# Vision tower on eight cores: the ScalarE and VectorE shares of a streamed table sum re-timed around the first attention

## The chip, the cores and the metric

The kernel runs on the 8 cores of one Trainium2 chip. Every core runs the same program on 8 of the 64 images, with its own copy of all weights; the cores do not talk to each other. The metric is the device time of the slowest core in microseconds. The profile is one execution, and its page and rows are those of the slowest core, core 4, where nothing else is said.

## The reference

The reference is a small vision tower: patch embedding, then four layers, each an attention-like part and a feed-forward part, with a layer norm ahead of each, on tokens of width 192 (38 per image, 304 per core). What matters here is the attention of layer 0:

```
xn = _layernorm(x, ln_w)
avg_wte = jnp.mean(wte, axis=0)                 # wte is 50257 x 192
Q = xn[:, None, :, :] * W_qk[None, :, None, :]  # 12 heads
attn = softmax(causal(Q @ Q.T / sqrt(192)))
Vv = xn[:, None, :, :] - avg_wte
out = (attn @ Vv) * (1 / arange(1, S + 1))[:, None]
out = out.reshape(B, S, 12 * 192) @ W_o.T
```

The rows of a softmax add up to one. So the average of the table leaves the attention as one constant row per token, scaled by 1/(position + 1): avg_wte times the sum of the output weights W_o over the 12 heads. The kernel uses that. The attention is computed without the average; beside it the 50257 x 192 table (38.6 MB) is streamed from HBM and summed; the product of the table sum with the head-summed output weights is added to the tokens afterwards.

## The kernel before, in words

**The table stream.** The table is laid out with 128 partitions and cut along its rows into 28 chunks, 0 to 27, each 128 x (3 x 896) float32, 1344 KB. The last one, 27, is loaded in three parts. A small tail of 61.5 KB is loaded apart. SyncE issues one transfer per chunk in order (`stream`, line 436) into five slots of SBUF, chunk n into slot n mod 5. Before it issues chunk n it waits until chunk n-5 has been summed, by a semaphore that counts how often the slot was freed. It is one queue: a chunk that can't be issued holds back all that follow. After chunk 27 come the constants of the later layers (`rest`, 1281 KB, and the int8 weights) and then, once chunk 23 is freed, the first expert's weights, the `late` constants and the other experts.

**Who sums a chunk.** The list `WTE_ON_DVE` says which chunks VectorE takes. It sums one with one `tensor_reduce` (line 484, in `table_dve`). ScalarE takes the others through `Table.take(pieces)` (line 463): a piece is one of a chunk's three columns of 896, summed by the accumulator of an activation. `take(n)` does the next n pieces of ScalarE's chunks in order, goes on to ScalarE's next chunk when one is done, waits for a chunk's transfer ahead of its first piece, and frees the slot behind its third. All engines run in order, so a piece whose chunk hasn't landed holds back whatever ScalarE has to do after it.

**Layer 0's attention** (`Tokens12`) works on four pairs of images, p = 0 to 3. For each pair: VectorE expands the keys (line 985), TensorE makes the scores (line 899), VectorE masks them and subtracts the maximum (lines 541 to 546), ScalarE takes the exponential (line 1065), VectorE normalises and splits the probabilities (lines 999 to 1011), TensorE turns them (line 918), ScalarE copies them out of PSUM (line 1115, here called the copy of pair p), and TensorE mixes them with the values (`mix`, line 928). ScalarE copies the values (line 1070) and the results of the mix (`take`, line 1080); the mix of a pair has four matmuls on two banks, so the last two wait for ScalarE's first two copies. Then `project` multiplies by the output weights (line 938): 96 matmuls for pairs 0 and 1, and 96 for pairs 2 and 3. TensorE's order at the end is project(0), mix of pair 3, project(1). ScalarE's order there is the copies of the mix of pair 2, table pieces, the output of project(0) (line 1087), the copies of the mix of pair 3, table pieces, the output of project(1).

VectorE puts chunk 4 ahead of the first scores, and one chunk behind the normalising of each pair 1, 2 and 3. Behind the attention it does `wo_dve` (lines 489 and 491: the sum of the output weights over the heads, and that of the table's tail), and then six chunks.

**The end of the stage.** When all three engines are through, they meet (`Stages.end`: each drains and waits for the others). VectorE adds the attention's result to the tokens (line 385), TensorE spreads the head-summed weights over the partitions (`wo_pe`, line 501, which waits for line 489), and VectorE copies them (`half_dve`, line 507). The engines meet again. Then ScalarE sums what is left of its chunks (`Table.rest`) and VectorE of its own (`off_dve`), chunk 27 is shared between them, VectorE adds up all partial sums (line 531), TensorE multiplies (line 515), and VectorE adds the row to the tokens (line 534). Layer norm 2 and all of the rest of the tower follow from there.

**Warming.** `warm` puts matmuls on constants (line 301) where TensorE would be idle. There is none in layer 0's attention.

Of the kernel before, what the change touches and what calls it, by code (L numbers as in the profile page):

```python
# [70 lines left out]
WTE_WARMED = 12  # L71
ROUNDED_BY_ACT = 2
WTE_LAST = WTE_CH - 1
WTE_ON_DVE = (4, 8, 10, 12, 14, 15, 17, 18, 20, 22, 24, 26)
WTE_DVE_OPEN, WTE_DVE_PAIRS, WTE_DVE_ATTENTION = 1, 4, 10
PATCH_WARMED = 20
GAP = 32
# [89 lines left out]
def build(nc, spec, t_in, out):  # L167
    with ExitStack() as ctx:
# [76 lines left out]
        def cnt(name, base=0):  # L245
            return counts[name].at(base)
# [205 lines left out]
        class Table:  # L452
            def __init__(self, act):
                self.act, self.c, self.j = act, 0, 0

            def take(self, pieces):
                for _ in range(pieces):
# [7 lines left out]
                    if self.j == WTE_J:  # L465
                        last.then_inc(slot_freed[self.c % SLOTS], 1)
                        self.j, self.c = 0, self.c + 1
                        while self.c in WTE_ON_DVE:
                            self.c += 1
# [11 lines left out]
        def table_dve(dve, chunks):  # L481
            for c in chunks:
                dve.wait_ge(*loaded(c))
                nc.vector.tensor_reduce(wte_parts[:, :, c:c + 1], table_chunk(c), AX_X, ALU.add).then_inc(slot_freed[c % SLOTS], 1)  # L484


        def wo_dve(dve, ch):
            dve.wait_ge(load_wo, 16)
            nc.vector.tensor_reduce(wo_sum[:, :, :], layer0.wo.rearrange("p (m h) e -> p m e h", m=KT), AX_X, ALU.add).then_inc(cnt("wo_total").sem, 1)
            dve.wait_ge(load_tail, 16)  # L490
            ch.step(nc.vector.tensor_reduce(wte_parts[:, :, WTE_CH:WTE_CH + 1], wte_tail[:, :].rearrange("p (j n) -> p j n", j=WTE_J), AX_X, ALU.add))
# [27 lines left out]
        def off_dve(dve):  # L519
            table_dve(dve, WTE_ON_DVE[WTE_DVE_ATTENTION:])  # L520
            x = table_chunk(WTE_LAST)
            dve.wait_ge(load_last[1], 16)
            nc.vector.tensor_reduce(wte_parts[:, 1, WTE_LAST:WTE_CH], x[:, 1, :], AX_X, ALU.add)
            dve.wait_ge(*loaded(WTE_LAST))
            nc.vector.tensor_reduce(wte_parts[:, 2, WTE_CH + 1:WTE_CH + 2], x[:, 2, WTE_N // 2:], AX_X, ALU.add).then_inc(cnt("wte_third").sem, 1)
            for b in range(SLOTS):
                dve.wait_ge(slot_freed[b], len(range(b, WTE_LAST, SLOTS)))
            for ended in (cnt("wte_ended"), cnt("wte_third")):
                dve.wait_ge(ended.sem, ended.done(0))
            dve.sem_inc(slot_freed[WTE_LAST % SLOTS], 1)  # L530
            nc.vector.tensor_reduce(wte_sum[:, :], wte_parts[:, :, :], AX_X, ALU.add).then_inc(cnt("wte_total").sem, 1)
            dve.wait_ge(cnt("off_sum").sem, cnt("off_sum").done(0))
            for t in range(TILES):
                nc.vector.scalar_tensor_tensor(tile_h(h, t), bank[0:ROWS[t], 3, 0:DIM], const("nreg_off")[0:ROWS[t], t:t + 1], tile_h(h, t),
                                               ALU.mult, ALU.add)
# [335 lines left out]
        class Tokens12:  # L871
# [99 lines left out]
            def dve(self, dve, ch):  # L971
# [55 lines left out]
                def open_(g):  # L1027
# [4 lines left out]
                    expand(u + 1, 1, 1)  # L1032
                    table_dve(dve, WTE_ON_DVE[0:WTE_DVE_OPEN])
                    part1(u, 0)
# [4 lines left out]
                def group(g):  # L1039
                    u = g * PAIRS  # L1040
                    for p in range(1, PAIRS):
                        if p + 1 < PAIRS:
                            expand(u + p + 1, p + 1, (p + 1) % 2)
                        part2(u + p, p % 2)
                        table_dve(dve, WTE_ON_DVE[WTE_DVE_OPEN + p - 1:WTE_DVE_OPEN + p])
                        if p + 1 < PAIRS:
                            part1(u + p + 1, (p + 1) % 2)

                open_(0)
                group(0)  # L1050
                wo_dve(dve, ch)
                table_dve(dve, WTE_ON_DVE[WTE_DVE_PAIRS:WTE_DVE_ATTENTION])

            def act(self, act, ch, table):
                copied, v_sum, v_in, scored = cnt("tokens_copied"), cnt("v_sum"), cnt("v_in"), cnt("scores_ready")
                shifted, exped, turned, p_in = cnt("shifted"), cnt("exped"), cnt("turned_probs"), cnt("probs_in")
                wo_sum, wo_taken, o_sum, o_taken = cnt("wo_sum"), cnt("wo_taken"), cnt("o_sum"), cnt("o_taken")

                ch.step(nc.scalar.activation(self.a[:, :, GT:GPAD], xT[:, :, 0:GPAD - GT], ACT.Copy))
                ch.settle()  # L1060


                def exp(u, b):
                    act.wait_ge(shifted.sem, shifted.done(u))
                    nc.scalar.activation(self.s[b], self.s[b], ACT.Exp, scale=float(DIM) ** -0.5).then_inc(exped.sem, 1)


                def value(u, b):
                    act.wait_ge(v_sum.sem, v_sum.done(u))
                    nc.scalar.activation(self.v[b].bitcast(F32R), bank[0:G3, 4, 0:2 * DIM].rearrange("p (i n) -> p i n", i=2), ACT.Copy).then_inc(v_in.sem, 1)  # L1070


                def take(u, p, g):
                    if p % 2 == 0:
                        act.wait_ge(wo_sum.sem, wo_sum.freed(2 * g + p // 2))
                    for n in range(4):
                        img, m = divmod(n, 2)
                        at = (2 * (p % 2) + img) * SEQ
                        act.wait_ge(o_sum.sem, o_sum.done(4 * u + n))
                        nc.scalar.activation(self.att[p // 2][:, m, :, at:at + SEQ],  # L1080
                                             bank[0:KD, 5 + n % 2, 0:HEADS * SEQ].rearrange("p (h t) -> p h t", t=SEQ), ACT.Copy).then_inc(o_taken.sem, 1)


                def output(g, quad):
                    q = 2 * g + quad
                    act.wait_ge(wo_sum.sem, wo_sum.done(q))
                    nc.scalar.activation(zT[0:KD, 0:KT, g * GT + quad * 4 * SEQ:g * GT + (quad + 1) * 4 * SEQ],
                                         bank[0:KD, 7, 0:KT * 4 * SEQ].rearrange("p (m n) -> p m n", m=KT), ACT.Copy).then_inc(wo_taken.sem, 1)


                def copy(g):
                    u = g * PAIRS
                    act.wait_ge(v_sum.sem, v_sum.done(u - 1))
                    act.wait_ge(scored.sem, scored.done(u - 1))
                    nc.scalar.activation(self.a[:, :, 0:GT], xT[:, :, g * GT:(g + 1) * GT], ACT.Copy).then_inc(copied.sem, 1)


                def open_(g):
                    u = g * PAIRS
                    exp(u, 0)  # L1100
                    value(u, 0)
                    table.take(3)
                    exp(u + 1, 1)


                def group(g):
                    u = g * PAIRS
                    for p in range(PAIRS):
                        b = p % 2
                        act.wait_ge(turned.sem, turned.done(u + p))  # L1110
                        if p >= 2:

                            act.wait_ge(o_sum.sem, o_sum.done(4 * (u + p) - 5))
                        for img in range(2):
                            last = nc.scalar.activation(self.pt[b][:, img].bitcast(F32R), bank[0:G3, 1:4, :].rearrange("p k (h n) -> p (k h) n", n=P)[:, :, img * SLOT:img * SLOT + SEQ], ACT.Copy)
                        last.then_inc(p_in.sem, 1)
                        table.take(1)
                        if p + 2 < PAIRS:
                            exp(u + p + 2, b)
                            table.take(1)  # L1120
                        if p:
                            take(u + p - 1, p - 1, g)
                        if p == 2:
                            table.take(1)
                        if p + 1 < PAIRS:
                            value(u + p + 1, (p + 1) % 2)
                            table.take(1)
                    table.take(9)
                    output(g, 0)
                    take(u + PAIRS - 1, PAIRS - 1, g)  # L1130
                    table.take(3)
                    output(g, 1)

                copy(0)
                table.take(6)
                open_(0)
                table.take(2)
                group(0)


# [1663 lines left out]
```

## Time and profile before

| | us |
|---|---|
| median of 3 runs | 700.94 |
| lowest and highest run | 674.04, 702.41 |
| the profiled execution's own time | 669.68 |
| its span on core 4 (the cores: 664.4 to 667.9) | 667.9 |
| VectorE's busy time | 453.3 |
| ScalarE's busy time | 302.3 |
| TensorE's busy time | 544.1 |

The busy times are of the whole span, over stages with different limits. The stage of this change lies between about 35 us, where the attention opens, and 146 us, where the table's sum is complete. Times in rows are counted from the start of the core's span, so those of two cores may be apart by an unknown small offset.

### The profile page before, as it was taken

Reading aid. Unit: us, or ns where it says so; the run is one execution under the profiler, and the core shown is the slowest. Engines: PE = TensorE matmul, PEld = TensorE weight load, DVE = VectorE, ACT = ScalarE, POOL = GpSimd, SP = SyncE. Lnnn points to the kernel's source line nnn. Section 1 sums busy time; section 2 is a strip of 40 time slices with the busy share of each in tenths; the row PEclk is TensorE's granted clock in tenths of the full one; section 3 lists DMA queues with packets and bytes.
Section 4 is the critical chain, followed back from the end, with each engine's and each line's share of the span. In section 5 each row is a group of like instructions: output and inputs, shape, how many; then the busy total and the mean of one; then the engine's idle time right before and its main releaser. Section 6 shows DMA issues by size and latency. Waiting matters only on the chain.

```text
span 667.9 us, 9337 instructions; the slowest of 8 cores (664.4 to 667.9 us)
## 1 busy us (share of the span) xinstructions
PE 544.1 (81%) x3446; PEld 423.2 (63%) x3471; DVE 453.3 (68%) x840; ACT 302.3 (45%) x607; POOL 115.5 (17%) x144
## 2 busy tenths in 40 slices
PE   5543683947989899998767788998889989989996
PEld 3212383923576799964556545997467745679996
DVE  2369784265757999747599965123688557579985
ACT  1364664253027777447465511111324332577771
POOL 0000000002330000034177722000243205100000
PEclk9757577878999999998977799999979999999999
DMA  8999599999500244510000000377100000004200
GB/s 259 286 342 319 168 300 341 346 338 341 189 1 2 83 166 166 176 73 1 0 1 0 1 0 1 103 248 263 50 2 1 1 1 1 1 1 166 83 1 15
DMA packets 9390, 80.82 MB, mean 121 GB/s; under 512 B 1281, under 2 KB 1826, under 8 KB 2466
## 3 DMA queue, kind: packets, MB, share of 16 engines
q1 hardware_dynamic: 9346, 80.23, 35.7%
q8 instruction: 28, 0.46, 0.3%
q14 instruction: 16, 0.13, 0.1%
HBM read 80.00 MB, written 0.23 MB: 120 GB/s over the span
## 4 chain that ended last, share of the span: by engine, by line
PE 40%; DVE 26%; issue 11%; DMA 10%; POOL 5%; ACT 5%; ACTq 1%; DVEq 1%; SPq 1%; PEldq 0%; POOLq 0%; PEld 0%
DMA slot<-in_wte 10%; PE bank L1616 8%; PE bank L1582 8%; DVE arena L2393 5%; PE bank L301 3%; PE bank L1864 2%; POOL arena L591 2%; DVE wte_parts L484 2%; PE bank L1854 2%; PE bank L690 2%; PE bank L1855 2%; POOL arena L1191 2%; DVE wide L1726 2%; DVE arena L2375 1%; PE bank L366 1%
## 5 line engine op out<-in xcount | busy, mean ns | idle before, releaser
L301 PE MATMUL bank<-resident 128*128 128x512 bf16 (+1 forms) x380 | 100.5, 398 | 28.8 <-POOL rounded L2101 9.3
L301 PEld LDWEIGHTS bank<-resident 128*128 128x128 bf16 x405 | 38.2, 103 | 76.5 <-POOL rounded L2101 14.6
L1616 PE MATMUL bank<-split_mem 128*128 128x304 f32 x480 | 73.6, 302 | 7.7 <-DVE split_mem L1737 3.9
L1582 PE MATMUL bank<-split_mem 128*128 128x304 f32 x480 | 74.9, 304 | 1.0 <-ACT wide L1659 1.0
L1616 PEld LDWEIGHTS bank<-split_mem 128*128 128x128 f32 x480 | 68.4, 188 | 9.1 <-DVE split_mem L1547 4.8
L1582 PEld LDWEIGHTS bank<-split_mem 128*128 128x128 f32 x480 | 69.1, 188 | 1.8 <-ACT wide L1659 1.4
L463 ACT ACTIVATE slot<-slot 128x896 f32<-128x896 f32 x45 | 42.2, 938 | 26.8 <-DMA slot<-in_wte 25.3
L484 DVE TENSOR_REDUCE wte_parts<-slot 128x3 f32<-128x2688 f32 x12 | 35.3, 2948 | 16.9 <-DMA slot<-in_wte 16.7
L1737 DVE TENSOR_TENSOR split_mem<-wide,split_mem 128x608 fp32r<-128x608 f32 x48 | 37.9, 790 | 9.5 <-ACT split_mem L1648 9.0
L2115 POOL TENSOR_TENSOR arena<-arena 128x608 f32<-128x608 f32 x24 | 35.6, 1485 | 16.5 <-DVE arena L2375 11.8
L1726 DVE TENSOR_TENSOR wide<-wide,bank 128x608 f32<-128x608 f32 x48 | 37.4, 779 | 0.0
L2393 DVE TENSOR_TENSOR_SCAN arena<-arena,bank 128x304 f32<-128x304 f32 x48 | 34.7, 765 | 1.7 <-ACT arena L2301 1.7
L1659 ACT ACTIVATE wide<-bank,rest 128x304 f32<-128x304 f32 x48 | 24.0, 512 | 13.3 <-PE bank L1582 11.4
L1659 ACT ACTIVATE wide<-bank,late 128x304 f32<-128x304 f32 x48 | 23.9, 512 | 13.2 <-PE bank L1582 11.4
L325 ACT ACT_TABLE_LOAD x17 | 21.8, 1283 | 16.8 <-DMA resident<-in_resident 10.5
L1648 ACT ACTIVATE split_mem<-wide 128x608 fp32r<-128x608 f32 x32 | 22.6, 707 | 13.0 <-DVE wide L1726 12.7
L1540 DVE TENSOR_TENSOR split_mem<-slot,split_mem 128x1536 fp32r<-128x1536 f32 x16 | 28.0, 1752 | 0.3
L595 POOL MEMSET zT<- 1x304 f32 x2 | 0.7, 346 | 155.0 <-DVEq L2426 149.4
L2301 ACT ACTIVATE arena<-bank 128x296 f32<-128x296 f32 x48 | 17.3, 412 | 15.9 <-PE bank L2205 15.9
L1945 DVE TENSOR_REDUCE sparse_mem<-bank 95x1 f32<-95x2 f32 x8 | 1.2, 155 | 33.9 <-PE bank L1874 27.1
L1389 ACT ACTIVATE arena<-arena 128x608 f32<-128x608 f32 x12 | 8.5, 711 | 34.4 <-DVE arena L1322 34.4
L1525 ACT ACTIVATE split_mem<-slot 128x1536 fp32r<-128x1536 f32 x16 | 23.7, 1482 | 0.9 <-DVEq L2426 0.7
(364 smaller groups left out, 1160.2 us busy)
## 6 DMA issues: line engine op xcount, KB each, us to landing
slot<-in_wte SPq DMA_DIRECT2D x27, 1344.0 KB, 17.0
slot<-in_experts SPq DMA_DIRECT2D x24, 1344.0 KB, 7.0
late<-in_late SPq DMA_DIRECT2D x1, 3360.0 KB, 23.7
late<-in_wo SPq DMA_DIRECT2D x1, 1728.0 KB, 24.9
slot<-in_wte SPq DMA_DIRECT2D x3, 448.0 KB, 17.3
rest<-in_rest SPq DMA_DIRECT2D x1, 1281.0 KB, 18.8
arena<-in_patches SPq DMA_DIRECT2D x1, 912.0 KB
arena<-in_w_emb SPq DMA_DIRECT2D x1, 576.0 KB
```

Of the source, the lines that this page charges most:

```text
L301: nc.tensor.matmul(bank[:, b, first:], constants[:, 0:P], constants[:, first:], start=True, stop=True)
L463: last = nc.scalar.activation(x[:, self.j, :], x[:, self.j, :], ACT.Copy, accum_out=wte_parts[:, self.j, self.c:self.c + 1])
L484: nc.vector.tensor_reduce(wte_parts[:, :, c:c + 1], table_chunk(c), AX_X, ALU.add).then_inc(slot_freed[c % SLOTS], 1)
L1525: nc.scalar.activation(self.w1_high[e % 2].bitcast(F32R), self.raw(e)[0], ACT.Copy).then_inc(cnt("w1_high").sem, 1)
L1540: nc.vector.tensor_tensor(self.w1_low[e % 2].bitcast(F32R), self.raw(e)[0], self.w1_high[e % 2], ALU.subtract).then_inc(low.sem, 1)
L1582: last = nc.tensor.matmul(bank[:, n % 4, 0:TOKENS], r32(w), r32(x), start=(i == 0), stop=(i == len(pairs) - 1))
L1616: last = nc.tensor.matmul(bank[:, y, 0:TOKENS], r32(w2[:, f, own:own + P]), r32(x), start=(e == 0 and f == 0 and i in (0, 3)), stop=(e == ...
L1659: nc.scalar.activation(self.hid[e % 2][:, f, :], bank[:, n % 4, 0:TOKENS], ACT.Gelu, bias=self.b1[:, n:n + 1]).then_inc(self.h_ready.sem, 1)
L1726: product = V.tensor_tensor(self.hid[b][:, part], self.hid[b][:, part], gate, ALU.mult)
L1737: V.tensor_tensor(self.hid_low[b][:, part].bitcast(F32R), self.hid[b][:, part], self.hid_high[b][:, part], ALU.subtract).then_inc(self.hid ...
L2115: nc.gpsimd.tensor_tensor(self.weighed[n % 2].rearrange("p (t n) -> p n t", n=STATE), st, self.qb[:, :, img * SEQ:(img + 1) * SEQ], ALU.mu ...
L2393: last = V.tensor_tensor_scan(self.state[n % STATES][:, half * GT:(half + 1) * GT], self.decay[b][:, half * GT:(half + 1) * GT], bank[:, 2 ...
```

## The change

Four edits:

- Chunks 10 and 11 are exchanged: ScalarE sums 10, VectorE sums 11.
- VectorE's `wo_dve` moves from ahead of its six chunks (14, 15, 17, 18, 20, 22) to behind them.
- ScalarE's pieces are put elsewhere. Behind the opening `take(2)` becomes `take(3)`. Behind the copies of pairs 0, 1, 2 and 3 `take(1)` becomes 3, 3, 2 and 1. Ahead of the output of project(0) `take(9)` becomes `take(3)`. The number of pieces in the stage is 33 before and after.
- No instruction is added or removed.

```
-WTE_ON_DVE = (4, 8, 10, 12, 14, 15, 17, 18, 20, 22, 24, 26)
+WTE_ON_DVE = (4, 8, 11, 12, 14, 15, 17, 18, 20, 22, 24, 26)
...
                 open_(0)
                 group(0)
+                table_dve(dve, WTE_ON_DVE[WTE_DVE_PAIRS:WTE_DVE_ATTENTION])
                 wo_dve(dve, ch)
-                table_dve(dve, WTE_ON_DVE[WTE_DVE_PAIRS:WTE_DVE_ATTENTION])
...
                         last.then_inc(p_in.sem, 1)
-                        table.take(1)
+                        table.take((3, 3, 2, 1)[p])
                         if p + 2 < PAIRS:
                             exp(u + p + 2, b)
                             table.take(1)
...
-                    table.take(9)
+                    table.take(3)
                     output(g, 0)
...
                 open_(0)
-                table.take(2)
+                table.take(3)
                 group(0)
```

The order of ScalarE's pieces that follows (p names the pair, the numbers are chunks):

| place | before | after |
|---|---|---|
| behind the opening | 6 6 | 6 6 6 |
| behind the copy of pair 0 | 6 | 7 7 7 |
| behind exp(2); behind the values of pair 1 | 7; 7 | 9; 9 |
| behind the copy of pair 1 | 7 | 9 10 10 |
| behind exp(3); behind the values of pair 2 | 9; 9 | 10; 13 |
| behind the copy of pair 2 | 9 | 13 13 |
| behind the copies of mix 1; behind the values of pair 3 | 11; 11 | 16; 16 |
| behind the copy of pair 3 | 11 | 16 |
| ahead of the output of project(0) | 13 13 13 16 16 16 19 19 19 | 19 19 19 |
| ahead of the output of project(1) | 21 21 21 | 21 21 21 |

## Rows read from the trace of the kernel before

**Rows 1.** the page: its first line, and the chain that ended last, by line

```profile
span 667.9 us, 9337 instructions; the slowest of 8 cores (664.4 to 667.9 us)
...
DMA slot<-in_wte 10%; PE bank L1616 8%; PE bank L1582 8%; DVE arena L2393 5%; PE bank L301 3%; PE bank L1864 2%; POOL arena L591 2%; DVE wte_parts L484 2%; PE bank L1854 2%; PE bank L690 2%; PE bank L1855 2%; POOL arena L1191 2%; DVE wide L1726 2%; DVE arena L2375 1%; PE bank L366 1%
```

**Rows 2.** the chain of waits, 88 to 156 us: start us, us, what

```profile
127.18 17.76 DMA slot<-in_wte
...
146.00 0.26 DVE wte_sum L531
```

**Rows 3.** the timeline of SyncE, DMA issues: start us, us, engine, line, operation, count

```profile
69.39 0.81 SPq L436 DMA_DIRECT2D slot<-in_wte  x2
...
82.05 0.80 SPq L436 DMA_DIRECT2D slot<-in_wte  x2
```

**Rows 4.** windows, core 4: length, busy PE, PEld, DVE, ACT, POOL; clock; DMA share; GB/s

```profile
66.00:72.00 6.00, 4.90 (x14) 1.76 (x14) 5.86 (x7) 3.37 (x9) 0.00 (x0) 0.50 0.23 73
78.00:84.00 6.00, 4.96 (x21) 3.93 (x20) 3.79 (x3) 4.95 (x12) 0.00 (x0) 0.50 0.34 131
84.00:112.00 28.00, 19.23 (x113) 18.04 (x111) 20.20 (x7) 12.60 (x27) 0.00 (x0) 0.80 1.00 319
...
72.00:74.00 2.00, 0.00 (x0) 0.00 (x0) 1.93 (x4) 0.00 (x0) 0.00 (x0) 0.50 1.01 301
76.00:78.00 2.00, 1.62 (x6) 1.28 (x7) 0.61 (x1) 1.65 (x5) 0.00 (x0) 0.50 0.98 274
```

**Rows 5.** the same view of core 5

```profile
66.00:72.00 6.00, 4.90 (x14) 1.76 (x14) 5.86 (x8) 2.80 (x7) 0.00 (x0) 0.50 0.57 194
78.00:84.00 6.00, 4.46 (x25) 3.72 (x24) 4.35 (x4) 5.19 (x11) 0.00 (x0) 0.78 0.29 86
84.00:112.00 28.00, 17.87 (x107) 16.47 (x105) 19.64 (x6) 13.76 (x31) 0.00 (x0) 0.74 1.00 330
...
72.00:74.00 2.00, 0.00 (x0) 0.00 (x0) 1.70 (x3) 0.20 (x1) 0.00 (x0) 0.50 1.07 403
```

**Rows 6.** the timeline of ScalarE: start, us; in brackets idle time before, releaser

```profile
57.99 0.99 ACT L1115 ACTIVATE rounded<-bank 114x456 fp32r<-114x456 f32 x2 [3.30 <-PE bank L918]
...
64.74 0.58 ACT L1065 ACTIVATE arena<-arena 128x456 f32<-128x456 f32 x1 [4.83 <-DVE arena L546]
...
74.38 0.58 ACT L1065 ACTIVATE arena<-arena 128x456 f32<-128x456 f32 x1 [5.01 <-DVE arena L546]
...
84.13 0.94 ACT L463 ACTIVATE slot<-slot 128x896 f32<-128x896 f32 x1
...
99.12 0.95 ACT L463 ACTIVATE slot<-slot 128x896 f32<-128x896 f32 x1 [5.86 <-DMA slot<-in_wte]
...
111.34 0.95 ACT L463 ACTIVATE slot<-slot 128x896 f32<-128x896 f32 x1 [9.31 <-DMA slot<-in_wte]
...
114.15 0.40 ACT L1087 ACTIVATE zT<-bank 96x304 f32<-96x304 f32 x1
```

**Rows 7.** the timeline of VectorE

```profile
84.26 8.13 DVE L489 TENSOR_REDUCE wo_sum<-late 96x384 f32<-96x4608 f32 x1
...
123.16 2.95 DVE L484 TENSOR_REDUCE wte_parts<-slot 128x3 f32<-128x2688 f32 x1 [4.84 <-DMA slot<-in_wte]
...
136.22 2.96 DVE L484 TENSOR_REDUCE wte_parts<-slot 128x3 f32<-128x2688 f32 x1 [0.20 <-DVEq L2426]
```

**Rows 8.** the timeline of TensorE

```profile
89.68 15.54 PE L938 MATMUL bank<-wide,late 96*96 96x152 f32 x96
...
116.81 15.69 PE L938 MATMUL bank<-arena,late 96*96 96x152 f32 x96 [0.64 <-ACT arena L1080]
```

**Rows 9.** windows of line 938 alone: busy PE and PEld, granted clock, DMA share, GB/s

```profile
128.00:130.00 2.00, 2.00 (x17) 2.00 (x16) 1.00 1.00 349
```

**Rows 10.** windows again: TensorE's granted clock behind two of its pauses

```profile
88.00:90.00 2.00, 1.25 (x4) 0.88 (x5) 2.00 (x1) 1.76 (x6) 0.00 (x0) 0.73 1.01 280
108.00:110.00 2.00, 0.00 (x0) 0.00 (x0) 2.00 (x1) 0.00 (x0) 0.00 (x0) 0.85 1.02 339
```

More of the change, by code:

```diff
@@ L73 @@
 WTE_LAST = WTE_CH - 1
-WTE_ON_DVE = (4, 8, 10, 12, 14, 15, 17, 18, 20, 22, 24, 26)
+WTE_ON_DVE = (4, 8, 11, 12, 14, 15, 17, 18, 20, 22, 24, 26)
 WTE_DVE_OPEN, WTE_DVE_PAIRS, WTE_DVE_ATTENTION = 1, 4, 10
@@ L1050, in dve @@
                 group(0)
+                table_dve(dve, WTE_ON_DVE[WTE_DVE_PAIRS:WTE_DVE_ATTENTION])
                 wo_dve(dve, ch)
-                table_dve(dve, WTE_ON_DVE[WTE_DVE_PAIRS:WTE_DVE_ATTENTION])
             def act(self, act, ch, table):
@@ L1116, in group @@
                         last.then_inc(p_in.sem, 1)
-                        table.take(1)
+                        table.take((3, 3, 2, 1)[p])
                         if p + 2 < PAIRS:
@@ L1127, in group @@
                             table.take(1)
-                    table.take(9)
+                    table.take(3)
                     output(g, 0)
@@ L1136, in act @@
                 open_(0)
-                table.take(2)
+                table.take(3)
                 group(0)
```

## The prediction

> **What bounds the kernel now.** I read the page first, for whether the table's transfers are on the chain that ended last: they are its largest entry, 10% of a span of 667.9 us [rows 1]. Then the chain in order of time, to see where. From 88 us on it is made of waits for table chunks. The last is the transfer of chunk 27, issued at 127.18 and landed 17.76 us later, at 144.94. The last sum of the table starts 1.06 us behind it, at 146.00, and everything later follows [rows 2]. So a microsecond counts here only if the last chunk lands earlier and nobody is late for it.
>
> Next the windows, for whether the stream itself is full. From 84 us on it is (share 1.00, 319 GB/s). Earlier it runs dry twice: share 0.23 in 66 to 72 us and 0.34 in 78 to 84 us [rows 4]. SyncE's rows name the cause. Chunks 12 and 13 are issued together at 69.39, 14 and 15 together at 82.05 [rows 3]: the first of each two waited until ScalarE had freed chunk 7 and chunk 9, of which it sums one piece at a time. Meanwhile ScalarE sits idle 3.30 us ahead of the copy of pair 0, 4.83 us ahead of exp(2) and 5.01 us ahead of exp(3) [rows 6]. The stream is short of free slots while the engine that frees them waits for the attention.
>
> **The stream's gain.** With a piece at 0.93 us, chunk 7 is freed behind the copy of pair 0 (57.99 + 0.99 + 3 x 0.93 = 61.8, before 69.4), chunk 9 behind that of pair 1 (about 69.3, before 82.0) and chunk 10 one piece behind exp(3) (about 75.9). Chunks 12, 14 and 15 are issued by then, each before the stream is empty, so both gaps close. What that is worth has two ends. By core 4's own share, 6 x 0.77 + 6 x 0.66 = 8.6 us. Its neighbour, core 5, ran at 403 GB/s in 72 to 74 us, where core 4 had 301 [rows 4, 5]; if the two draw on one source, some of each gap was lent. Together they moved 267 and 217 GB/s in the two gaps against 649 when full, which is 6 x (1 - 267/649) + 6 x (1 - 217/649) = 7.5 us lost. I take 8.0, the middle. Chunk 27 then lands at 136.9, chunk 16 (before 99.1) at 91.1, 19 (before 111.3) at 103.3, 22 (before 123.2) at 115.2 [rows 6, 7].
>
> The Trainium skill (HBM Reference, Specifications) says that the two cores of a pair share about 716 GB/s, some 358 each, and that one streaming alone gets more. The trace agrees in kind: 403 GB/s beside a neighbour's 301. By that rule the end of 7.5 us would be the right one.
>
> **Each edit on the engines.** One more piece behind the opening lies in the idle 3.30 us; two more behind the copy of pair 0, 1.9 us, in the 4.83; two more behind the copy of pair 1 in the 5.01 [rows 6]. They cost nothing while VectorE stays the later one there. Chunk 11 in VectorE's place behind pair 2 may come up to 0.5 us late for it; below it is swallowed.
>
> The pieces behind pair 2 do cost. Before, ScalarE's piece at 84.13 was of chunk 11, long landed [rows 6]. Now it is the first of chunk 16, placed ahead of the values of pair 3, and chunk 16 lands at 91.1. ScalarE waits there, and behind it stand those values, the copy of pair 3 and the copies of mix 2, for which TensorE's project(0) waits. So project(0) starts 91.1 - 84.1 = 7.0 us later, at 96.7, and ends at 112.2 [rows 8]. This is the new wait of the change.
>
> It is paid back behind that. Before, ScalarE was held by nine pieces ahead of the output of project(0), the last three of chunk 19 at 111.34 behind 9.31 us of waiting. The output came at 114.15, 8.9 us after project(0) had ended (105.22) [rows 6, 8]. Now it holds three, done at about 106.2, so the output comes at 112.2. project(1) followed the output by 2.66 us; with 0.4 more for the two matmuls of mix 3 that now stand right behind project(0), it starts at 115.3 in place of 116.81.
>
> Then the clock. project(1) took 15.69 us because TensorE had idled over 9 us ahead of it: the granted clock had fallen to its lower level (1.2 GHz) within 108 to 110 us [rows 10] and came back in mid-project. At the full 2.4 GHz it does 17 matmuls in 2 us [rows 9], so 96 take 11.3 us. Now TensorE's pauses ahead of project(1) are under 1.5 us in all, with four matmuls between them. I take the full clock: project(1) ends at 126.6, before 132.5.
>
> **wo_dve moved.** Its 8.13 us leave the place ahead of chunk 14 and stand behind chunk 22: 115.2 + 2.95 + 8.13 = 126.3 [rows 7], 126.6 with the small reduction of the tail. TensorE's line 501 wants it right behind project(1), at 126.6. Its cover is just enough; beyond it each us of lateness is a us of the stage. Ahead of chunk 14 it would have cost about 5 us of VectorE's lead over a fuller stream. The late constants' transfer also waits for it, but that is queued behind the table.
>
> **The end.** Before, VectorE's first reduction behind the two meetings started 3.7 us after project(1) ended (136.22 against 132.50) [rows 7, 8]. Now 130.3. Two whole chunks take 5.9 us, to 136.2, the third of chunk 27 and the half behind it 1.7, the last meeting 0.4: 138.3. The transfer gives 136.9 + 1.06 = 138.0. Both bounds meet there, 8 us ahead of 146.0. Later transfers (the constants behind chunk 27, the experts) move up with the stream, and the rest of the tower is unchanged work. Sum: 669.7 - 8.0 = **661.7** for the profiled execution. The median of the three runs, 700.94, lies 31 us above that execution, and no row says why; I move the same 8 us there: **693**.
>
> **Rivals.**
> - *The lent bandwidth.* The gain is 7.5 us or less: 662.2, or 693.4. For it the 403 GB/s, against it that the cores' gaps don't coincide fully and the sum of rates varies. 0.20.
> - *The clock is not kept.* If TensorE's short pauses drop it, project(1) takes 15.7 us again, the reductions start at 134.7, and the last sum at 142.7: gain 3.3, 666.4 or 697.6. For it: in 88 to 90 us the clock fell (0.73) behind sparse work and a pause of only 2.4 us. Against it: in 108 to 110 it fell (0.85) more than 3 us after the last matmul [rows 10], and TensorE is now busy for 15 us before. 0.17.
> - *A part of the gap stays.* Chunk 16's late freeing opens a gap of its own, or only one of the two closes: gain 3 to 5. By 91 us chunks 17 to 20 are issued, which speaks against it. 0.07.
> - *Slower: the pace falls.* All cores now stream without a break, and nothing says that they get 319 GB/s each. Chunks 12 to 27 are 16 transfers; before they took from 66.6 to 144.94 us, 4.9 us each with the gaps, and at 319 GB/s (1344 KB) 4.3 us. At 281 GB/s the gain is nil. At 274, the lowest full window [rows 4], it is 5.0 us each, and the end is 2 us later: 671.7, or 703. Windows of that rate stand alone among fuller ones. 0.06.
> - *The change does more.* ScalarE's wait for chunk 16 is no loss by itself, since the stream's end would bound without it too. So nothing in this stage gives more than about 9 us. 0.03 for something unseen.
>
> The forecast itself has 0.47.
>
> **How the numbers follow.** A difference of 2% is about what a measurement of this kernel can tell from no change; that is 13.4 us of the profiled execution. The forecast is 1.2%, and no named mechanism passes 2%. But the lowest run (674.04) lies 0.6% above the profiled one, so a comparison may come out near the bound: faster 0.11, same 0.84, slower 0.05, of which the pace is the mechanism. The range must hold both the level of the lower runs and that of the median. Low: the profiled execution less 8.6, and 2 us for its scatter, 659. High: 702.41 less 3.3, 699. The forecast's own ranges are 659 to 666 at the lower level and 691 to 695 at the median's.
>
> **What would show it.** SyncE issues chunk 12 near 62 us and 14 near 69. No window between 60 and 137 us has a share much under 0.9. ScalarE shows one new wait for a table transfer, of about 5.5 us, ahead of the values of pair 3 near 91 us, and project(0) starts near 96.7. The output of project(0) follows its end at once. project(1) takes about 11.3 us at a clock of 1.00. Line 489 ends within 0.5 us of project(1). The last sum starts near 138. A wait of TensorE for line 489 over 1 us, a second project of 15 us, or a full stream under 300 GB/s would show me wrong.

## The result and the profile after

| | before | after |
|---|---|---|
| runs | 671.19, 674.04, 700.94, 702.41 | 663.22, 663.89, 664.74, 665.64 |
| median, us | 687.49 | 664.32 |
| the profiled execution's own time | 669.68 | 665.64 |
| spans of the cores | 664.4 to 667.9 | 656.6 to 663.9 |

The ratio of after to before is 0.9877, with a 95% interval from 0.9829 to 0.9926. That is some 8 us less, with an interval of 5 to 11; by the 2% bound it is no change. The medians can't be set against each other: in two of the four runs before, one die ran at a lower clock than the other and the time was 4% longer; none of after did, and the ratio leaves such runs out.

A span differs by several us between cores that do the same, and between executions. So the stage is read from its own marks, as the mean of the eight cores in one profiled execution (us from each core's first instruction; the landings are those of the chunk's last packet):

| | before | after |
|---|---|---|
| first exp (line 1065) | 45.8 | 46.7 |
| chunk 16 landed | 97.0 | 89.5 |
| project(0) starts | 88.4 | 95.1 |
| project(1) starts, takes | 115.2, 15.1 | 112.2, 14.1 |
| line 489 ends | 91.4 | 125.1 |
| VectorE's first reduction behind the meetings | 134.0 | 130.0 |
| chunk 27 landed | 142.5 | 134.8 |
| last sum (line 531) starts | 143.6 | 137.6 |
| from there to the end | 522.6 | 522.1 |

The last sum starts 6.0 us earlier, the mean span is 6.4 us shorter, and the rest of the tower takes what it took (over the thirteen profiled executions of this document that part scatters from 520.9 to 524.7 us). So the whole change is in this stage.

The page of after, core 7: its first line, and the chain that ended last by line.

```profile
span 663.9 us, 9362 instructions; the slowest of 8 cores (656.6 to 663.9 us)
...
DMA slot<-in_wte 9%; PE bank L1616 9%; PE bank L1582 9%; PE bank L301 4%; PE bank L938 4%; DVE arena L2393 3%; PE bank L1864 2%; POOL arena L591 2%; POOL arena L1191 2%; PE bank L1854 2%; PE bank L690 2%; PE bank L1855 2%; DVE arena L2375 1%; PE bank L366 1%; PE bank L667 1%
```

Against [rows 1] the transfers' share is little smaller, but line 938, project, is now in the list with 4%: part of what was a chain of transfers now goes through TensorE.

SyncE's issues of chunks 12, then 14, then 15 and 16 (start us, us, engine, line, operation, count):

```profile
61.59 0.33 SPq L436 DMA_DIRECT2D slot<-in_wte  x1
...
69.18 0.33 SPq L436 DMA_DIRECT2D slot<-in_wte  x1
...
76.64 0.80 SPq L436 DMA_DIRECT2D slot<-in_wte  x2
```

Chunk 12 was issued at 69.39 before and chunk 14 at 82.05 [rows 3]. The same windows as [rows 4] (length, busy PE, PEld, DVE, ACT, POOL, granted clock, DMA share, GB/s):

```profile
66.00:72.00 6.00, 4.90 (x14) 1.76 (x14) 5.00 (x7) 5.02 (x12) 0.00 (x0) 0.50 1.00 335
78.00:84.00 6.00, 4.20 (x19) 3.48 (x17) 3.06 (x3) 5.29 (x12) 0.00 (x0) 0.50 0.97 346
84.00:112.00 28.00, 20.96 (x118) 18.92 (x118) 15.65 (x6) 11.88 (x27) 0.00 (x0) 0.72 1.00 336
```

The shares of 0.23 and 0.34 are now 1.00 and 0.97: both gaps are closed. The full stretch behind them ran at 336 GB/s, not slower than before (319).

ScalarE's timeline, core 7 (start us, us; in brackets idle time before and its releaser):

```profile
57.78 0.99 ACT L1115 ACTIVATE rounded<-bank 114x456 fp32r<-114x456 f32 x2 [2.37 <-PE bank L918]
...
64.52 0.58 ACT L1065 ACTIVATE arena<-arena 128x456 f32<-128x456 f32 x1 [2.96 <-DVE arena L546]
...
75.10 0.58 ACT L1065 ACTIVATE arena<-arena 128x456 f32<-128x456 f32 x1 [4.08 <-DVE arena L546]
...
84.90 0.99 ACT L1080 ACTIVATE wide<-bank 96x456 f32<-96x456 f32 x2 [0.35 <-PE bank L928]
90.32 0.95 ACT L463 ACTIVATE slot<-slot 128x896 f32<-128x896 f32 x1 [4.43 <-DMA slot<-in_wte]
...
102.46 0.95 ACT L463 ACTIVATE slot<-slot 128x896 f32<-128x896 f32 x1 [5.78 <-DMA slot<-in_wte]
...
110.47 0.42 ACT L1087 ACTIVATE zT<-bank 96x304 f32<-96x304 f32 x1 [5.11 <-PE bank L938]
```

The pieces moved forward eat into the three idle times (before 3.30, 4.83 and 5.01 [rows 6]), but all three remain. The new wait is there: 4.43 us for chunk 16, landed at 90.3. Behind project(0) the output comes at once, at 110.47; the wait in its brackets is for TensorE, not for a table piece.

TensorE's timeline, and line 938 alone by windows (length, busy PE and PEld, granted clock, DMA share, GB/s), core 7:

```profile
95.88 14.55 PE L938 MATMUL bank<-wide,late 96*96 96x152 f32 x96
110.17 0.68 PE L928 MATMUL bank<-rounded 114*96 114x456 f32 x2
111.39 0.89 PE L928 MATMUL bank<-rounded 114*96 114x456 f32 x2 [0.54 <-ACT arena L1080]
112.92 14.31 PE L938 MATMUL bank<-arena,late 96*96 96x152 f32 x96 [0.64 <-ACT arena L1080]
```

```profile
112.00:114.00 2.00, 1.08 (x7) 1.09 (x8) 0.90 0.96 333
114.00:116.00 2.00, 2.00 (x10) 2.00 (x9) 0.50 0.99 323
116.00:118.00 2.00, 2.00 (x13) 2.00 (x12) 0.75 1.03 331
```

The pauses ahead of project(1) are 0.54 and 0.64 us, yet the granted clock falls just behind the second, and project(1) takes 14.31 us.

VectorE's timeline:

```profile
94.25 2.95 DVE L484 TENSOR_REDUCE wte_parts<-slot 128x3 f32<-128x2688 f32 x1 [3.46 <-DMA slot<-in_wte]
...
117.50 8.09 DVE L489 TENSOR_REDUCE wo_sum<-late 96x384 f32<-96x4608 f32 x1
...
130.95 5.82 DVE L484 TENSOR_REDUCE wte_parts<-slot 128x3 f32<-128x2688 f32 x2 [0.20 <-DVEq L2426]
...
138.56 0.25 DVE L531 TENSOR_REDUCE wte_sum<-wte_parts 128x3 f32<-128x90 f32 x1 [0.27 <-DVEq L530]
```

Chunk 27 had landed at 135.6 on this core. The last sum starts 2.96 us behind it, not 1.06 as before [rows 2]: VectorE is busy without a break from 130.95 to 138.3. The stream no longer sets the end; the path through the attention and the meetings does. The chain of waits of core 7 goes that way (start us, us, what); the transfer in it is that of chunk 16:

```profile
77.01 13.28 DMA slot<-in_wte
...
96.08 14.37 PE bank L938 x96
...
112.92 14.33 PE bank L938 x96
...
128.49 1.48 PE bank L501 x16
```

### The profile page after: what moved, and what is told of

Same layout as the page of the kernel before. It is cut to its first block, busy times and chain, and to the rows that moved or that the text cites. A ratio compares the mean times of both kernels' runs of the same rounds, so it can differ in the third digit from the quotient of the medians.

```text
span 663.9 us, 9362 instructions; the slowest of 8 cores (656.6 to 663.9 us)
## 1 busy us (share of the span) xinstructions
PE 548.4 (83%) x3471; PEld 423.1 (64%) x3471; DVE 453.5 (68%) x840; ACT 302.7 (46%) x607; POOL 115.4 (17%) x144
## 4 chain that ended last, share of the span: by engine, by line
PE 49%; DVE 16%; issue 12%; DMA 9%; POOL 6%; ACT 4%; SPq 1%; DVEq 1%; ACTq 0%; POOLq 0%; PEldq 0%; PEld 0%
DMA slot<-in_wte 9%; PE bank L1616 9%; PE bank L1582 9%; PE bank L301 4%; PE bank L938 4%; DVE arena L2393 3%; PE bank L1864 2%; POOL arena L591 2%; POOL arena L1191 2%; PE bank L1854 2%; PE bank L690 2%; PE bank L1855 2%; DVE arena L2375 1%; PE bank L366 1%; PE bank L667 1%
## 5 line engine op out<-in xcount | busy, mean ns | idle before, releaser
L301 PE MATMUL bank<-resident 128*128 128x512 bf16 (+1 forms) x405 | 108.8, 405 | 29.7 <-POOL rounded L2101 11.5
L1616 PE MATMUL bank<-split_mem 128*128 128x304 f32 x480 | 74.7, 305 | 6.4 <-DVE split_mem L1737 3.8
L1582 PE MATMUL bank<-split_mem 128*128 128x304 f32 x480 | 76.7, 309 | 1.0 <-ACT wide L1659 1.0
L1616 PEld LDWEIGHTS bank<-split_mem 128*128 128x128 f32 x480 | 69.7, 191 | 7.4 <-issue 4.3
L1582 PEld LDWEIGHTS bank<-split_mem 128*128 128x128 f32 x480 | 70.9, 193 | 1.8 <-ACT wide L1659 1.5
L463 ACT ACTIVATE slot<-slot 128x896 f32<-128x896 f32 x45 | 42.2, 941 | 16.8 <-DMA slot<-in_wte 15.2
L899 PE MATMUL bank<-arena 96*64 96x456 f32 x32 | 12.3, 915 | 14.8 <-DVE arena L985 9.3
```

The source lines that it names most:

```text
L301: nc.tensor.matmul(bank[:, b, first:], constants[:, 0:P], constants[:, first:], start=True, stop=True)
L463: last = nc.scalar.activation(x[:, self.j, :], x[:, self.j, :], ACT.Copy, accum_out=wte_parts[:, self.j, self.c:self.c + 1])
L1582: last = nc.tensor.matmul(bank[:, n % 4, 0:TOKENS], r32(w), r32(x), start=(i == 0), stop=(i == len(pairs) - 1))
L1616: last = nc.tensor.matmul(bank[:, y, 0:TOKENS], r32(w2[:, f, own:own + P]), r32(x), start=(e == 0 and f == 0 and i in (0, 3)), stop=(e == ...
```

## The experiments

All marks are means of the eight cores, as above. "From exp" is the time from the first exp to the last sum, which takes out that the first exp comes up to 1.6 us apart in these executions. All ratios are to the kernel before, with 95% intervals. Runs e1 to e4 were on one chip, e5 to e11 on another.

| | project(0) | project(1), takes | 489 ends | behind meetings | 27 landed | last sum | from exp | ratio |
|---|---|---|---|---|---|---|---|---|
| before | 88.4 | 115.2, 15.1 | 91.4 | 134.0 | 142.5 | 143.6 | 97.8 | |
| after | 95.1 | 112.2, 14.1 | 125.1 | 130.0 | 134.8 | 137.6 | 90.9 | 0.9877 (0.9829 to 0.9926) |
| e1 | 88.7 | 106.1, 14.1 | 91.6 | 130.6 | 142.6 | 143.7 | 97.6 | 1.0001 (0.9970 to 1.0033) |
| e2 | 88.7 | 115.4, 15.2 | 132.9 | 137.3 | 142.7 | 144.9 | 98.9 | 1.0033 (1.0014 to 1.0052) |
| e3 | 94.1 | 111.9, 14.5 | 92.1 | 130.3 | 136.4 | 138.3 | 92.9 | 0.9901 (0.9872 to 0.9930) |
| e4 | 95.2 | 112.4, 13.9 | 124.8 | 130.1 | 134.4 | 137.7 | 91.7 | 0.9943 (0.9908 to 0.9979) |
| e5 | 89.6 | 106.5, 14.0 | 124.5 | 129.5 | 134.0 | 137.1 | 91.0 | 0.9854 (0.9795 to 0.9913) |
| e6 | 94.5 | 111.8, 12.6 | 124.6 | 128.4 | 133.9 | 136.0 | 90.1 | 0.9895 (0.9839 to 0.9950) |
| e7 | 94.2 | 114.5, 15.0 | 124.1 | 133.3 | 133.9 | 140.9 | 95.4 | 0.9968 (0.9934 to 1.0002) |
| e8 (after) | 95.1 | 112.4, 13.9 | 125.0 | 130.0 | 134.4 | 137.6 | 91.5 | 0.9889 (0.9805 to 0.9973) |
| e9 | 88.9 | 106.9, 15.1 | 116.3 | 125.8 | 133.9 | 135.1 | 89.9 | 0.9891 (0.9837 to 0.9945) |
| e10 | 95.2 | 112.1, 12.6 | 117.1 | 128.5 | 134.6 | 136.1 | 89.3 | 0.9920 (0.9882 to 0.9957) |
| e11 (after) | 94.3 | 111.6, 13.9 | 124.5 | 129.3 | 134.1 | 136.9 | 90.9 | 0.9942 (0.9906 to 0.9977) |

The changed kernel stands there three times: from exp 90.9, 91.5 and 90.9, so a difference of 0.6 us or less tells nothing there. Its ratios, 0.9877, 0.9889 and 0.9942, are each clear of 1 and differ more than the marks do.

**e1, the hold alone.** Is the gain the filled stream, or the end of ScalarE's hold on the output of project(0)?

```
 (before)
-                    table.take(9)
+                    table.take(6)
                     output(g, 0)
                     take(u + PAIRS - 1, PAIRS - 1, g)
-                    table.take(3)
+                    table.take(6)
                     output(g, 1)
```

> The kernel before, with one edit: ScalarE's nine pieces ahead of the output of project(0) become six, and the three ahead of the output of project(1) become six. So ScalarE no longer holds the output of project(0) for chunk 19, but every slot is freed as late as before and the stream keeps its two gaps. Theory A (the gain is the filled stream): the output of project(0) comes near 105.5 us in place of 114.15 and project(1) starts 6 to 8 us earlier, yet chunk 27 still lands near 145 and the last sum starts within 1 us of before (mean of the cores 143.6); time ratio 0.998 to 1.002. Theory B (the gain is the end of ScalarE's hold on the output of project(0)): the last sum starts near 136 to 138, ratio 0.988 to 0.992.

Project(1) started 9.1 us earlier than before and ended 10.1 us earlier, at 120.2. The first reduction behind the meetings gained 3.4 of that (now VectorE's chunk 22, landed at 122.3, was the late one), and the last sum nothing: 0.1 us later; ratio 1.0001. TensorE's project(1) on core 4 (before 116.81 [rows 8]), and the chain of waits of core 0, the slowest (start us, us, what):

```profile
105.20 14.31 PE L938 MATMUL bank<-arena,late 96*96 96x152 f32 x96 [0.64 <-ACT arena L1080]
```

```profile
124.32 17.47 DMA slot<-in_wte
...
141.82 2.95 DVE wte_parts L484
...
146.62 0.26 DVE wte_sum L531
```

The engines are through early and the chain simply waits for the transfers. As long as the stream has its gaps, the attention's path is worth nothing. Theory A holds.

**e2, the move of the output weights alone.**

```
 (before)
                 group(0)
+                table_dve(dve, WTE_ON_DVE[WTE_DVE_PAIRS:WTE_DVE_ATTENTION])
                 wo_dve(dve, ch)
-                table_dve(dve, WTE_ON_DVE[WTE_DVE_PAIRS:WTE_DVE_ATTENTION])
```

> The kernel before with the sum of the output weights (lines 489, 491) moved behind VectorE's six chunks, and nothing else. Theory A: both gaps stay, chunk 27 lands as before; line 489 ends near 134.3, about when TensorE wants it, so the two meetings come 0 to 1 us later under cover of the stream: last sum within 0.5 us of before, ratio 0.999 to 1.002. Rival (the move frees chunk 14 and 15 earlier and is a large part of the gain): last sum 2 to 3 us earlier, ratio near 0.996.

Neither: the meetings came 3.3 us later, the last sum 1.3, ratio 1.0033 (1.0014 to 1.0052). No stream was gained (chunk 27 at 142.7), so the rival falls. But I had the price of a late line 489 wrong. The chain of waits of core 1:

```profile
127.14 8.15 DVEq L2426
...
135.34 1.22 PE bank L377 x6
136.56 2.78 PE bank L501 x16
...
140.33 4.19 DVE wte_parts L484 x2
```

Nothing of TensorE's work behind project(1) starts until VectorE has drained and come to the first meeting: the turning (line 377) and line 501 stand behind line 489, not only line 501. From the end of line 489 (132.9) to the first reduction it is 4.4 us, as from the end of project(1) it is 3.7.

**e3, the output weights put back in the changed kernel.**

```
 (after)
                 group(0)
-                table_dve(dve, WTE_ON_DVE[WTE_DVE_PAIRS:WTE_DVE_ATTENTION])
                 wo_dve(dve, ch)
+                table_dve(dve, WTE_ON_DVE[WTE_DVE_PAIRS:WTE_DVE_ATTENTION])
```

> The changed kernel with the sum of the output weights put back ahead of VectorE's six chunks. Chunk 14 is then freed near 96 us in place of 88. Theory A, in its form after the result: chunks 17 and 18 are queued by then, so at most a fraction of a us of gap opens, and TensorE has its sum early: last sum within 0.6 us of the changed kernel (mean of the cores 137.6), ratio to before 0.986 to 0.990. Rival: the move was needed; the stream runs dry once more near 98 to 102 us and 2 us or more are given back, ratio 0.991 or more.

VectorE's timeline and the windows of core 4 (columns as above):

```profile
84.42 8.03 DVE L489 TENSOR_REDUCE wo_sum<-late 96x384 f32<-96x4608 f32 x1
...
92.55 11.52 DVE L484 TENSOR_REDUCE wte_parts<-slot 128x3 f32<-128x2688 f32 x4
```

```profile
92.00:96.00 4.00, 2.61 (x9) 2.31 (x10) 4.00 (x4) 2.76 (x6) 0.00 (x0) 0.50 0.77 300
96.00:98.00 2.00, 2.00 (x10) 2.00 (x9) 2.00 (x1) 0.00 (x0) 0.00 (x0) 0.50 0.22 54
98.00:100.00 2.00, 2.00 (x14) 2.00 (x13) 2.00 (x2) 0.00 (x0) 0.00 (x0) 0.77 0.94 312
```

A gap is there, a share of 0.22 in 96 to 98 us: chunk 14, landed, waits 8 us for VectorE, and chunk 19 is issued late. Chunk 27 landed 1.6 us later, the last sum starts 0.7 us later, 1.4 to 2.0 from exp. Not all of that is the gap's: cores 6 and 7 had a granted clock of 0.81 in project(1) and took 15.22 us for it, and on the other six cores the last sum comes 92.1 us from exp, where the changed kernel has 90.6, 91.5 and 90.6 on the same six. The ratio, 0.9901, lies between the 0.990 of the one theory and the 0.991 of the other, and its interval holds both. The outcome lies between the two theories, then: the gap is real and mostly covered by the slack of the stream's end. With e2 it says what the move is: of no use alone, and worth 0.6 to 1.5 us of the stage once the other pieces fill the stream. It also says that the pieces and the exchange, without the move, bring most of the gain.

**e4, chunks 10 and 11 given back.**

```
 (after)
-WTE_ON_DVE = (4, 8, 11, 12, 14, 15, 17, 18, 20, 22, 24, 26)
+WTE_ON_DVE = (4, 8, 10, 12, 14, 15, 17, 18, 20, 22, 24, 26)
```

> The changed kernel with chunks 10 and 11 given back: VectorE sums 10, ScalarE 11. Theory A: VectorE loses its wait of 0.9 us for chunk 11 behind pair 2; ScalarE waits for chunk 11 up to 70.3 us under cover of its wait for exp(3). ScalarE waits for chunk 16 in any case, so the end moves by less than 0.4 us: last sum within 0.4 us of the changed kernel. Rival: chunk 11 as ScalarE's delays exp(3) or the issue of chunk 16 and the end is 1 us or more later.

The last sum starts at 137.7, as with the change (137.6); from exp 0.8 more than after, 0.2 more than e8. The ratio of 0.9943 looks like a loss, but the changed kernel had 0.9942 itself on another chip. The exchange is worth less than these runs tell; if it is worth anything it is under 1 us.

**e5, the wait for chunk 16 taken away.** By e1's reading the wait might be free. Here its pieces stand behind all that TensorE waits for.

```
 (after)
-                        table.take((3, 3, 2, 1)[p])
+                        table.take((3, 3, 2, 0)[p])
...
-                        if p == 2:
-                            table.take(1)
                         if p + 1 < PAIRS:
                             value(u + p + 1, (p + 1) % 2)
-                            table.take(1)
-                    table.take(3)
+                            table.take(1 if p < 2 else 0)
+                    table.take(6)
                     output(g, 0)
```

> The changed kernel with ScalarE's three pieces of chunk 16 moved out of the pairs, to the pieces ahead of the output of project(0) (six there in place of three, none behind the copies of mix 1, the values of pair 3 and the copy of pair 3). Theory A: ScalarE's new wait for chunk 16 costs TensorE about 6 us at project(0), which starts near 89 in place of 95.1 (mean of the cores) and project(1) near 107 in place of 112.2. But the gain at the end is cut off by what comes next: line 489 ends at 125.1, so the meeting is near 127.5, and chunk 27 lands at 134.8, after which 1.1 us are needed: last sum near 135.9 in place of 137.6, ratio to the kernel before 0.983 to 0.986. Rival (the wait for chunk 16 is free, since the end is bound by the stream): last sum within 0.3 us of 137.6.

Project(0) started 5.5 us earlier and project(1) 5.6, as expected. The last sum came only 0.5 us earlier; from exp it is 0 to 0.5 us. TensorE's and VectorE's timelines of core 2:

```profile
92.65 13.89 PE L938 MATMUL bank<-wide,late 96*96 96x152 f32 x96
...
109.62 12.64 PE L938 MATMUL bank<-arena,late 96*96 96x152 f32 x96 [0.64 <-ACT arena L1080]
128.08 1.22 PE L377 MATMUL bank<-resident,zT 96*128 96x96 f32 x6 [5.82 <-DVEq L2424]
```

```profile
119.86 7.93 DVE L489 TENSOR_REDUCE wo_sum<-late 96x384 f32<-96x4608 f32 x1
...
132.10 0.76 DVE L507 COPY wo_half<-bank 128x576 f32<-128x576 f32 x1 [2.42 <-PE bank L501]
```

Project(1) ends at 122.3, and TensorE stands idle for 5.82 us until line 489 is done: that, not the stream (chunk 27 at 134.0), is what cut the gain off, 5.0 us from line 489's end to the first reduction. My 127.5 for the meetings left out that all of TensorE's work comes behind it. So the wait for chunk 16 is real and costs TensorE 5.5 us, and what it costs the kernel is next to nothing, because line 489 is due just as late.

**e6, the clock ahead of project(1).**

```
 (after, in mix)
                         nc.tensor.matmul(bank[0:KD, 5 + n % 2, ...
+                        if u == PAIRS - 1 and n in (1, 3):
+                            warm(3, 0)
```

> The changed kernel with three 128x512 bf16 matmuls on constants behind the second and three behind the fourth matmul of the mix of pair 3, where TensorE waits for ScalarE. Theory A (the pauses ahead of project(1) make the granted clock fall, on 7 of 8 cores): project(1) then takes 12.6 us on nearly all cores in place of 14.3, and ends near 125.0; line 489 (125.1) now decides, so the last sum starts near 136.8, 0.8 us earlier. Rival (the clock falls for another reason, whatever TensorE does in the pauses): 14.3 us as in the changed kernel, start of project(1) up to 0.7 us later, last sum the same or later.

Project(1) took 12.64 us on all eight cores. Core 7, TensorE's row and the windows of its line (940 here):

```profile
111.91 12.64 PE L940 MATMUL bank<-arena,late 96*96 96x152 f32 x96
```

```profile
112.00:114.00 2.00, 2.00 (x16) 2.00 (x17) 1.00 0.97 339
114.00:116.00 2.00, 2.00 (x18) 2.00 (x17) 1.00 0.99 360
```

The clock stays at 1.00 and the last sum starts 1.6 us earlier than in after, 0.8 to 1.4 from exp. Six matmuls on constants in two pauses of half a us decide over 1.7 us of project(1). Line 489 (124.6) is now as late as project(1) (124.4). The time doesn't show the gain: the ratio is 0.9895, and 0.9889 for the changed kernel beside it (e8).

**e7, a hold put back in the changed kernel.**

```
 (after)
-                    table.take(3)
+                    table.take(6)
                     output(g, 0)
                     take(u + PAIRS - 1, PAIRS - 1, g)
-                    table.take(3)
                     output(g, 1)
```

> The changed kernel with chunk 21's three pieces put ahead of the output of project(0) again (six pieces there, none ahead of the output of project(1)). Chunk 21 lands near 110 on the mean of the cores, so ScalarE is through with it near 112.7 and the output of project(0) waits until then in place of 109.7. Theory A (behind the filled stream, the attention's path sets the end, so a hold now costs in full): project(1) starts 2.5 to 3.5 us later and the last sum as much: near 140.5, ratio to the kernel before 0.992 to 0.995. Rival (the stream still sets the end, as in the kernel before): last sum within 0.5 us of 137.6 up to the slack of 1.7 us.

The chain of waits of core 7:

```profile
93.26 17.77 DMA slot<-in_wte
...
111.05 2.90 ACT slot L463 x6
113.96 0.31 ACT zT L1087
...
116.53 14.98 PE bank L938 x96
```

Project(1) started 2.4 us later and took 0.9 us longer, the last sum started 3.3 us later (3.9 to 4.5 from exp), and more than half of the gain was gone (ratio 0.9968, outside the 0.992 to 0.995 that I had expected). The same kind of hold was worth nothing in e1. That is the turn: with the stream filled, the attention's path sets the end.

**e8, the changed kernel beside e5 to e7.**

> The changed kernel itself again, on the same chip as the three others, to compare them with. Every theory: last sum near 137.6 on the mean of the cores, project(1) of 14.3 us on most cores, ratio to the kernel before 0.985 to 0.991.

The marks repeat (137.6); the ratio does too, with an interval of 0.9805 to 0.9973.

**e9, both waits away.** e5 with line 489 between chunks 20 and 22.

```
 (e5)
-                table_dve(dve, WTE_ON_DVE[WTE_DVE_PAIRS:WTE_DVE_ATTENTION])
+                table_dve(dve, WTE_ON_DVE[WTE_DVE_PAIRS:WTE_DVE_ATTENTION - 1])
                 wo_dve(dve, ch)
+                table_dve(dve, WTE_ON_DVE[WTE_DVE_ATTENTION - 1:WTE_DVE_ATTENTION])
```

> The kernel of e5 (chunk 16's pieces out of the pairs) with the sum of the output weights moved one place forward, between VectorE's chunks 20 and 22. In e5 it ended at 124.5 us, 4 us behind project(1), and the engines meet before anything else is done. Here it ends near 117.5 and chunk 22 is summed by 120.5, so project(1) (end near 120.5) decides: meetings near 124.3. Then the stream is the bound again: chunk 27 lands near 134.4 and the last sum starts 1.1 us later, 135.5, 2.1 us ahead of the changed kernel (137.6) and 1.6 ahead of e5; ratio to the kernel before 0.982 to 0.987. Rival (the slot of chunk 22, freed 3 us later, opens a gap ahead of chunk 27): chunk 27 lands near 137 and nothing is won.

The meetings were over at 125.8, 4.2 us earlier than in after, chunk 27 landed at 133.9, and the last sum followed 1.2 us later, at 135.1. The chain of waits of core 4:

```profile
108.27 8.05 DVE wo_sum L489
...
120.40 13.20 DMA slot<-in_wte
...
134.66 0.26 DVE wte_sum L531
```

The stream is the bound again, with no gap ahead of chunk 27: the rival falls. Project(1) took 15.1 us here, a us more than in the changed kernel, and it didn't matter. With the wait for chunk 16 gone, project(0) ends before ScalarE has chunk 19, so a small hold of its output is back: TensorE paused 2.3 to 3.3 us ahead of the mix of pair 3 on five of the cores.

**e10, warmed, with line 489 forward.** The edits of e6 and e9's move.

> The changed kernel with both the matmuls on constants of e6 and the sum of the output weights between chunks 20 and 22; chunk 16's pieces stay in the pairs. project(1) takes 12.6 us and ends near 124.4; nothing else is late, so the meetings are over at 128.1 and the last sum starts near 135.7, 0.3 us ahead of e6 and 1.9 ahead of the changed kernel; ratio 0.983 to 0.988. Rival: as for e9.

Project(1) took 12.64 us on all eight cores again; the last sum 136.1, from exp 89.3, the shortest of all, 1.6 to 2.2 us below the changed kernel.

**e11, the changed kernel beside them.**

> The changed kernel on the same chip as e9 and e10. Last sum near 137.6 on the mean of the cores, ratio to the kernel before 0.986 to 0.990. If the ends of the stage carry through, e9 and e10 are 2 us (0.3%) below this one, which is less than what one execution differs from the next; so the stage's end is read from the rows, and the times can only not contradict it.

Last sum 136.9 and ratio 0.9942 (0.9906 to 0.9977), outside what I had expected. e9 and e10 are 0.9891 and 0.9920 beside it, outside what I had expected too. Their intervals overlap, so neither is shown to be faster than the changed kernel; what the marks show is that their stage ends earlier, by 1.7 and 0.7 us at the last sum and by 1.0 and 1.6 from exp. From the last sum to the end they took 523.3 and 524.7 us, e11 523.0: a gain of this size is lost in the scatter of the rest.

## Why the prediction was right, and where it was not

**The stream.** The decisive step, and it held. Both gaps closed, by the frees I named (chunk 12 issued at 61.6, 14 at 69.2, 15 at 76.6; forecast 61.8, 69.3, 75.9), and chunk 27 landed 7.7 us earlier on the mean of the cores. I had taken 8.0 between 8.6 and 7.5. Those ends came from the rows of cores 4 and 5, and on core 4 alone chunk 27 landed 9.2 us earlier (144.9 to 135.7), so a mean of eight cores can't choose between them: whether a gap was in part lent to the neighbour stays open. A sum over all cores fits the mean: from 60 to 90 us they moved 250 GB/s each before and 338 after, which at the pace of after is 30 x (1 - 250/338) = 7.8 us of transfers. The Trainium skill (HBM Reference, Specifications) gives a core of a streaming pair about 358 GB/s; the trace agrees as far as it goes, with 335 to 346 GB/s in the three windows of core 7 above. The rival that the pace falls is out: 336 GB/s against the 281 at which it would have decided.

**Pieces in idle time.** Held: ScalarE still waits 2.37, 2.96 and 4.08 us at the three places.

**The wait for chunk 16.** Held in place and size: forecast at 91.1 and 5.5 us, measured at 90.3 and 4.43 on core 7, and at 90.9 and 4.77 on core 4, whose rows the forecast had used. Project(0) started at 95.9 and 96.5 there, forecast 96.7.

**The hold taken away.** Held: the output of project(0) came when it ended. Project(1) started at 112.9, forecast 115.3, because the clock came back sooner in project(0) (14.55 us, forecast 15.54), chunk 16 was earlier, and the step from the output to project(1) was 2.45 us and not 3.1.

**The clock: this step failed.** "At the full 2.4 GHz ... 96 take 11.3 us", and that TensorE keeps it. Both halves were off. At the full clock they take 12.64 us (core 4 of after, and all cores in e6 and e10). I had divided by the 17 matmuls that a window of 2 us counts; that counts also those that lie across its edges, for each lasts 0.29 us while the next starts 0.13 us behind it (so [rows 9] can't be divided like that). A window of core 4 of after, at the full clock, counts 18:

```profile
114.00:116.00 2.00, 2.00 (x18) 2.00 (x17) 1.00 1.05 376
```

And 7 of 8 cores lost the clock behind the pauses, for 14.31 us: my rival, at a third of its price. The term was to be 4.4 us and was about 1.0 on the mean (15.1 to 14.1). e6 shows the cause: kept busy in the two pauses, every core has 12.64. That project(1) still ended close to the forecast, at 127.2 on core 7 for 126.6, was luck: it had started 2.4 us early, which hid most of the 3.0 us that it took too long.

**The output weights.** "Its cover is just enough" held in after: line 489 ends at 125.1, project(1) at 126.3 (apart by 1.2 us, where I had said 0.5). But the price was mis-stated: I had only line 501 wait for it, and the first meeting makes all of TensorE's work wait (e2, e5). It became the bound in e5 and e6. That the old place "would have cost about 5 us of VectorE's lead" is right in kind: e3 shows the gap it opens, 1.6 us.

**The end.** I had both bounds meet at 138. On the mean of the cores the stream would have allowed 135.9 (134.8 + 1.1) and the path took 137.6: 6.0 us at the last sum, forecast 8.0. Most of the missing part is the failed clock step: with the clock kept (e6) the last sum comes 1.6 us earlier, 0.8 to 1.4 from exp. More than that it could not give, as line 489 is then the later one. On core 4, whose rows I had used, it was 9.0 (146.0 to 137.0), but core 4 had been the latest of before. The ratio, 0.9877, is that of the forecast, 0.988, which its interval and the two repeats (0.9889, 0.9942) make partly luck: the marks say 0.991.

**The level.** As the number for the median, 693 was wrong by 29 us: the median of after is 664.32. I had added the 31 us by which the median of before lay above its profiled execution, and said that no row told why; they did not come again. The range, 659 to 699, held only because it kept the lower level open (659 to 666). For the profiled execution I had 661.7, and it took 665.64.

## What to carry to other kernels

When a stream of transfers is the longest thing in a stage, first look for windows in which it runs dry, and find which engine frees the slots late; work of that engine that can be cut into pieces belongs in its waits, up to the time at which the piece's own data lands. A hold or a late start of another engine is worth nothing while the stream is the bound (e1) and its full price once the stream is full (e7), so after such a change everything that was free has to be priced anew. A long operation that a meeting of the engines waits for belongs where the engine waits for data anyway, between two chunks, and not behind the last: in e9 that was 1.1 us from exp over e5, in e10 0.8 over e6, at the edge of what these marks tell, and no time shows it yet.

## What the runs showed of the hardware that was not expected

- Behind a pause of 0.54 us and one of 0.64 us, with two matmuls ahead of each, the granted clock of TensorE fell to its lower level early in project(1) on 7 of 8 cores (14.31 us in place of 12.64), and on 6 and 5 of 8 in the two repeats (e8, e11); six matmuls on constants in the pauses kept it on 16 of 16 cores (e6, e10). The length of the pauses alone doesn't decide: in e5 one core kept the clock behind pauses of 1.47 and 0.65 us.
- The float32 matmuls of line 938 (96 x 152) start 0.129 us apart at the full clock and 0.253 us apart at the lower one, while each is recorded as 0.29 us long: 96 of them take 12.64 us at the full clock.
- With both gaps closed on all eight cores the pace did not fall: from 84 to 112 us they moved 331 to 338 GB/s each, against 314 to 334 in the same stretch before.
